# A decoder layer in nine groups of sequences (2, seven times 4, 2) in place of eight of four

## The diff under test

The groups have sizes of their own: nine groups of 2, seven times 4, and 2 sequences. Every tile slice, semaphore count and loop over sequences follows the size of the group. A body whose experts belong to a group of two takes its places from tables of their own: the first such body from `PE_ZERO` and its like, which were there before, the last from new tables (`PE_TWO` and so on for each engine). The places of all other bodies, the counts of idle products and the splitting of weights over the places have other numbers too. The products for k and v of groups 0 and 1 are written to other PSUM banks (`keys_bank`), and the load of the second expert weights is issued later.

```diff
-GROUPS = SEQS // B
+SIZES = (2,)+(4,)*7+(2,)
+GROUPS = len(SIZES)
+BASE = tuple(sum(SIZES[:g]) for g in range(GROUPS + 1))
+PAIRS = tuple(n // 2 for n in BASE)
...
-PE_AT = dict(x_t=3, q=7, kv01=8, kv23=22, k_mean=28, kv=32, den=35, out=36, cx_t=43, v1=46, x1_t=54, k=54,
-             q_x=63, scores=(8, 8, 10, 12, 13, 14, 20, 20), max_t=26, scores_t=(29, 35, 39, 40), values=(39, 40,
-             42, 42), wo=55, x2_t=62, logits=0, c_t=57, b2=62, first=3, next=0, second=0, u_t=(43, 45), ao_t=49)
+PE_AT = dict(x_t=1, q=7, kv01=8, kv23=27, k_mean=30, kv=32, den=34, out=36, cx_t=42, v1=46, x1_t=58, k=51,
+             q_x=63, scores=(8, 8, 12, 13, 14, 17, 17, 21), max_t=26, scores_t=(29, 33, 39, 40), values=(37, 40,
+             41, 41), wo=55, x2_t=63, logits=3, c_t=52, b2=63, first=1, next=0, second=0, u_t=(42, 48), ao_t=50)
+PE_TWO = dict(x_t=0, q=52, kv01=39, kv23=51, k_mean=21, kv=48, den=0, out=25, cx_t=45, v1=24, x1_t=15, k=63,
+              q_x=0, scores=(8, 10, 17, 20, 32, 33, 42, 56), max_t=49, scores_t=(2, 17, 21, 32), values=(0, 2,
+              27, 30), wo=58, x2_t=59, logits=2, c_t=48, b2=60, first=2, next=1, second=1, u_t=(21, 38),
+              ao_t=14)
...
-PE_FILL0 = dict(q=2, kv01=12, kv23=5, k_mean=1, kv=1, den=2, out=0, v1=6, k=0, x1_t=42, q_x=3)
-PE_FILL1 = dict(q=19, kv01=4, kv23=4, scores=0, max_t=0, scores_t=20, kv=2, den=0, out=0, k_mean=7, values=25,
-                wo=2, q_x=1, x2_t=6, v1=3, x1_t=1, u_t=31)
+PE_FILL0 = dict(q=4, kv01=0, kv23=7, k_mean=0, kv=1, den=2, out=0, v1=0, k=0, x1_t=31, q_x=3)
+PE_FILL1 = dict(q=13, kv01=0, kv23=0, scores=4, max_t=2, scores_t=6, kv=0, den=4, out=0, k_mean=5, values=26,
+                wo=3, q_x=0, x2_t=8, v1=2, x1_t=10, u_t=21)
...
+        def keys_bank(a, j):
+
+            if isinstance(a, int) and a < 2:
+                return ((bY, bE)[a], bH[:, 1, :])[j]
+            return bE
...
+        def toks(g):
+
+            return SIZES[g] * P
...
             swap(0)
             load_w1()
-            load_w2()
             sp.wait_ge(s["i_rows"], 6)
...
             spread_q(0)
+            load_w2()
             max_rows(0)
...
                 for h in range(HALF):
 
                     since(pe, "gelu", HALF * (n - 1) + h + 1)
                     wh, wl = w1h[:, e, h * P:(h + 1) * P], w1l[:, e, h * P:(h + 1) * P]
-                    pe.matmul(bH[:, h, :], wh, x2h[:, :], start=True, stop=False)
-                    pe.matmul(bH[:, h, :], wh, x2l[:, :], start=False, stop=False)
-                    pe.matmul(bH[:, h, :], wl, x2h[:, :], start=False, stop=True).then_inc(s["h_p"], 1)
+                    t = toks(f)
+                    pe.matmul(bH[:, h, 0:t], wh, x2h[:, 0:t], start=True, stop=False)
+                    pe.matmul(bH[:, h, 0:t], wh, x2l[:, 0:t], start=False, stop=False)
+                    pe.matmul(bH[:, h, 0:t], wl, x2h[:, 0:t], start=False, stop=True).then_inc(s["h_p"], 1)
...
-                for b in range(B):
+                for b in range(SIZES[f]):
                     o, tok = second_bank(f, e, b)[:, b * P:(b + 1) * P], slice(b * P, (b + 1) * P)
...
-                main = PE_FIRST if g is None and f is None else PE_EARLY if f is None else PE_ZERO if one is not None else PE_AT
+                main = PE_FIRST if g is None and f is None else PE_EARLY if f is None else PE_ZERO if one is not None else PE_TWO if SIZES[f] < B else PE_AT
```

More of the change, by code:

```diff
@@ new lines @@
+PE_FIRST = dict(x_t=5, q=5, kv01=11, cx_t=28, kv23=35, v1=30, k=36, k_mean=48, kv=53, den=54, out=58, x1_t=60,
+                q_x=63)
+PE_EARLY = dict(scores=(0, 0, 0, 0, 0, 0, 0, 3), max_t=1, scores_t=(4, 13, 39, 50), values=(9, 26, 39, 39),
+                u_t=(38, 63), ao_t=40, wo=41, x2_t=53)
+PE_ONE = dict(x_t=0, q=0, kv01=0, kv23=0, k_mean=7, kv=8, den=15, out=19, cx_t=24, v1=31, k=41, x1_t=42, q_x=46)
+PE_ZERO = dict(x_t=2, q=6, kv01=12, kv23=19, k_mean=24, kv=27, den=29, out=30, cx_t=44, v1=52, x1_t=62, k=56,
+               q_x=63, scores=(8, 8, 11, 11, 16, 16, 16, 17), max_t=20, scores_t=(25, 29, 32, 37), values=(32,
+               37, 40, 43), wo=59, x2_t=63, logits=4, c_t=62, b2=63, first=0, next=1, second=1, u_t=(42, 49),
+               ao_t=53)
@@ L137, in build @@
+HIGH_W = (62, 70, 84, 87, 91, 95, 111)
+LOW_W = (29, 39, 66, 75, 92, 125, 126)
+SCALE_W = (120,)
+ROWS_W = (35, 45)
 def build(nc, A, consts, where, out):
@@ L465, in _ @@
             for half in range(2):
-                two = slice(2 * half, 2 * half + 2)
+                n = SIZES[GROUPS - 1] // 2
+                two = slice(n * half, n * half + n)
                 since(sp, "end_fin", half + 1)
-                sp.dma_start(out_dram[GROUPS - 1][:, two, :], fin[:, two, :]).then_inc(s["st_out"], 16)
+                sp.dma_start(of_group(out, GROUPS - 1)[:, two, :], fin[:, two, :]).then_inc(s["st_out"], 16)
             sp.wait_ge(s["st_out"], 16 * (GROUPS + 1))
@@ L553, in low @@
                     since(pool, "hi", len(BY_SCALAR) * f + BY_SCALAR.index(e) + 1)
-                pool.tensor_tensor(gl[:, j % SPLIT_RING, :, :], g32[:, e % RING, :, :], gh[:, j % SPLIT_RING, :, :], ALU.subtract).then_inc(s["lo"], 1)
+                pool.tensor_tensor(gl[:, j % SPLIT_RING, :, 0:toks(f)], g32[:, e % RING, :, 0:toks(f)], gh[:, j % SPLIT_RING, :, 0:toks(f)], ALU.subtract).then_inc(s["lo"], 1)
             def body(f, g, a, one=None):
                 nonlocal at
-                main = POOL_FIRST if g is None and f is None else POOL_EARLY if f is None else POOL_ZERO if one is not None else POOL_AT
+                main = POOL_FIRST if g is None and f is None else POOL_EARLY if f is None else POOL_ZERO if one is not None else POOL_TWO if SIZES[f] < B else POOL_AT
                 for e in range(E):
@@ L667, in cross @@
                     since(act, "ld_mx", 2 * 16 * g)
-                    act.copy(mx_t[:, :], bA[0:2 * HEADS, 0:B * P // 2].bitcast(F16)).then_inc(s["mxt_c"], 1)
-                for pair in range(2):
+                    act.copy(mx_t[:, 0:toks(g)], bA[0:2 * HEADS, 0:toks(g) // 2].bitcast(F16)).then_inc(s["mxt_c"], 1)
+                for pair in range(SIZES[g] // 2):
                     if p == at["u"][pair]:
-                        since(act, "av_p", 2 * (2 * g + pair + 1))
-                        since(act, "u_tp", 2 * (g - 1) + pair + 1)
+                        since(act, "av_p", 2 * (PAIRS[g] + pair + 1))
+                        since(act, "u_tp", PAIRS[g])
                         act.copy(u[:, 2 * pair:2 * pair + 2, :, :].rearrange("p b r n -> p (b r n)"), values_bank(g)).then_inc(s["u"], 1)
@@ L677, in cross @@
                     since(act, "wo_p", g)
-                    act.copy(ao_t[:, :], bA).then_inc(s["ao_tc"], 1)
-                for b in range(B):
-                    n = B * g + b
+                    act.copy(ao_t[:, 0:toks(g)], bA[:, 0:toks(g)]).then_inc(s["ao_tc"], 1)
+                for b in range(SIZES[g]):
+                    n = BASE[g] + b
                     if p == at["scores_t"][b]:
@@ L722, in gelu @@
                         since(act, "y_p", n - RING + 1)
-                    act.activation(g32[:, e % RING, h, :], bH[:, h, :], ACT.Gelu, bias=b1[:, e, h:h + 1], scale=1.0 / WS).then_inc(s["gelu"], 1)
+                    act.activation(g32[:, e % RING, h, 0:toks(f)], bH[:, h, 0:toks(f)], ACT.Gelu, bias=b1[:, e, h:h + 1], scale=1.0 / WS).then_inc(s["gelu"], 1)
             def body(f, g, a, one=None):
                 nonlocal at
-                main = ACT_FIRST if g is None and f is None else ACT_EARLY if f is None else ACT_ZERO if one is not None else ACT_AT
+                main = ACT_FIRST if g is None and f is None else ACT_EARLY if f is None else ACT_ZERO if one is not None else ACT_TWO if SIZES[f] < B else ACT_AT
                 for e in range(E):
@@ L784, in linear @@
                     since(pe, "oz", a)
-                    since(pe, "u", 2 * (a - 1))
+                    since(pe, "u", PAIRS[max(a - 1, 0)])
                     since(pe, "acc_b2", a - 2)
-                    for b in range(B):
+                    for b in range(SIZES[a]):
                         m = pe.transpose(bE[:, b * P:(b + 1) * P], x[:, b, :], ident)
@@ L813, in linear @@
                     since(pe, "kg", a + 1)
-                    since(pe, "v", 2 * (a + 1))
+                    since(pe, "v", PAIRS[a + 1])
                     pe.wait_ge(s["i_ones"], 2)
-                    for b in range(B):
+                    for b in range(SIZES[a]):
                         m = pe.matmul(bE[:, b:b + 1], kg[:, b, :], mean_col[:, :], start=True, stop=True)
@@ L844, in entry @@
                     pe.wait_ge(s["ld_cx"], 16 * (a + 1))
-                    since(pe, "prob", B * a)
-                    for b in range(B):
+                    since(pe, "prob", BASE[a])
+                    for b in range(SIZES[a]):
                         m = pe.transpose(bC[:, b * CTX:(b + 1) * CTX], cx[:, b, :], ident[0:CTX, 0:CTX])
@@ L890, in cross @@
```

(38 more changed lines are left out.)

281 lines of the change are left out of this document (139 added, 142 removed).

## What the kernel has to compute

```python
def reference(x, ctx_1024, ...):
    x = _layernorm(x + _L0_attn_ref(x, ...))                    # linear attention, with a residual and norm of its own
    x = _layernorm(x + _L0_xattn_ref(x, ctx_1024, ctx_1024, ...))
    x = _layernorm(x + _L0_ffn_ref(x, ...))

# linear attention
q = gelu(x @ Wq.T + bq) + 0.21; k = gelu(x @ Wk.T + bk) + 0.21; v = x @ Wv.T + bv
z = 1.0 / (einsum('bhnd,bhd->bhn', qh, kh.mean(axis=2)) + 1e-06)
kv = einsum('bhnd,bhne->bhde', rope(kh) * scale, vh * scale)
out = einsum('bhnd,bhde->bhne', rope(qh), kv) * z[..., None]

# cross-attention
attn = softmax(einsum('bhqd,bhkd->bhqk', Q, K) / sqrt(8)); out = einsum('bhqk,bhkd->bhqd', attn, V) @ Wo + bo

# experts: every token goes through all 16, weighted by c (zero outside its top 4)
hmid = gelu(x @ w1e + b1e); acc = acc + (hmid @ w2e + b2e) * ce[:, None]
```

## The kernel as it stood

| | us |
|---|---|
| time, median of 3 runs | 613.41 (612.04 to 615.21) |
| the profiled execution, time | 610.56 |
| its span in the trace | 608.6 |
| TensorE (PE) busy in it | 573.3 (94%) |
| VectorE (DVE) | 445.2 (73%) |
| ScalarE (ACT) | 404.2 (66%) |
| GpSimd (POOL) | 314.0 (52%) |

### Its profile

One profiled execution on the slowest core, in us unless ns is written; L12 is line 12 of the kernel. 1 busy time (PEld: TensorE's weight loads), 2 busy tenths in 40 slices (PEclk: granted clock), 3 DMA queues, 4 the chain that ended last, 5 costly groups with the idle time before them and its releaser, 6 DMA issues. The chain is left out here.

```text
span 608.6 us, 17220 instructions
## 1 busy us (share of the span) xinstructions
PE 573.3 (94%) x6780; PEld 411.7 (68%) x6780; DVE 445.2 (73%) x1504; ACT 404.2 (66%) x520; POOL 314.0 (52%) x199
## 2 busy tenths in 40 slices
PE   7988889999999999999999999999999989899994
PEld 3534646777677767787687867786687756676664
DVE  2646678667887789788787888789878887276456
ACT  3326566876579665976589566975588657966661
POOL 6446425464357535754456445834566436255553
PEclk9998989999999999999999999999999999999998
DMA  5940120001100120003000220003000110000000
GB/s 114 265 128 20 30 80 11 21 13 29 46 22 2 46 72 11 13 3 91 29 20 3 57 64 20 3 18 102 2 22 3 34 57 4 3 19 1 2 18 18
DMA packets 31607, 23.08 MB, mean 38 GB/s; under 512 B 2808, under 2 KB 30216, under 8 KB 31528
## 3 DMA queue, kind: packets, MB, share of 16 engines
q1 hardware_dynamic: 30089, 20.78, 11.5%
q0 software_dynamic: 352, 0.43, 0.5%
q10 hardware_dynamic: 1087, 0.77, 0.5%
HBM read 13.90 MB, written 5.46 MB: 32 GB/s over the span
## 5 line engine op out<-in xcount | busy, mean ns | idle before, releaser
L554 POOL TENSOR_TENSOR gl<-g,gh 128x1024 f16<-128x1024 f32 x96 | 204.1, 2135 | 172.4 <-ACT gh L712 105.8
L723 ACT ACTIVATE g<-ps,b 128x512 f32<-128x512 f32 x256 | 168.6, 686 | 88.7 <-PE ps L1010 87.3
L1379 DVE SCALAR_TENSOR_TENSOR acc<-ps,cw,acc 128x128 f32<-128x128 f32 x448 | 126.0, 345 | 65.9 <-PE ps L1031 49.3
L1029 PE MATMUL ps<-w2h,gh 128*128 128x128 f16 x768 | 133.6, 219 | 1.9 <-DVE acc L1379 1.5
L1031 PE MATMUL ps<-w2h,gl 128*128 128x128 f16 x768 | 133.4, 219 | 0.0
L1030 PE MATMUL ps<-w2l,gh 128*128 128x128 f16 x768 | 133.4, 219 | 0.0
L1008 PE MATMUL ps<-x2h,w1h 128*128 128x512 f16 x256 | 98.1, 383 | 4.5 <-ACT g L723 4.5
L1009 PE MATMUL ps<-x2l,w1h 128*128 128x512 f16 x256 | 97.4, 380 | 0.0
L1010 PE MATMUL ps<-x2h,w1l 128*128 128x512 f16 x256 | 97.3, 380 | 0.0
L1029 PEld LDWEIGHTS ps<-w2h,gh 128*128 128x128 f16 x768 | 75.1, 98 | 18.1 <-issue 10.8
L1030 PEld LDWEIGHTS ps<-w2l,gh 128*128 128x128 f16 x768 | 75.1, 98 | 5.4 <-issue 1.6
(11 more groups left out here) (190 smaller groups left out, 893.6 us busy)
## 6 DMA issues: line engine op xcount, KB each, us to landing
q_rep<-q_parts SPq DMA_DIRECT2D x24, 128.0 KB
x<-in_x SPq DMA_DIRECT2D x8, 256.0 KB, 3.3
q_swap<-q SPq DMA_DIRECT2D x16, 128.0 KB, 2.1
w_stage<-in_L_ffn_w SPq DMA_DIRECT2D x1, 2048.0 KB, 9.9
q_parts<-qx SPq DMA_DIRECT2D x16, 128.0 KB, 2.1
k_rep<-k_parts SPq DMA_DIRECT2D x24, 77.0 KB
out<-fin SPq DMA_DIRECT2D x7, 256.0 KB, 2.4
g<-in_L_ffn_w SPq DMA_DIRECT2D x6, 256.0 KB, 5.5
```

What stands on the lines that cost most here:

```text
L554: pool.tensor_tensor(gl[:, j % SPLIT_RING, :, :], g32[:, e % RING, :, :], gh[:, j % SPLIT_RING, :, :], ALU.subtract).then_inc(s["lo"], 1)
L723: act.activation(g32[:, e % RING, h, :], bH[:, h, :], ACT.Gelu, bias=b1[:, e, h:h + 1], scale=1.0 / WS).then_inc(s["gelu"], 1)
L1029: pe.matmul(o, ghb, w2h[:, j, h, :], start=(h == 0), stop=False)
L1379: m = dve.scalar_tensor_tensor(out=(acc_all if e == E - 1 else acc)[:, b, :], in0=second_bank(f, e)[:, b * P:(b + 1) * P], scalar=cw[:, b, ...
```

## On the chip

Change in run time: +1.3%.

The changed kernel takes 621.41 us (616.98 to 623.38, 4 runs) where the kernel before takes 613.6: 1.0133 times as long, 95% interval 1.0095 to 1.0171. The change makes it 1.3% slower.

What follows compares the result with a forecast made beforehand. TensorE was taken to bound the kernel from 87.4 us on, after about 85 us without experts. Head -18, moved attentions +8, small bodies +3 and +2, tail -1 summed to -6 us: 607 us, range 596 to 618.

Steps and rivals of the forecast that it cites:

- 3 us lost in the first small body: First small body: 25 us of experts against 17 us of attentions, whose chain hardly fits into 42 us; 3 us lost.
- the 42 us that were meant to hold it: First small body: the time into which the chain of the attentions was said hardly to fit.
- the idle products of the head: Head before the change: idle products fill TensorE's time, 35.6 us of its 72.52 busy.
- to fall from 85 to 67 us: Head, before any expert can run: with half of group 0 it takes 67 us, a gain of 18.
- half of the serial steps: Head: four of eight 794 ns reductions and two of four 1,874 ns exponentials go, and vector operations get narrower.
- The last small group was to cost 2 us: Last small body: less for ScalarE and GpSimd to hide behind, half-width products gain less than half; 2 us lost.
- 1 us of a shorter tail: End of the kernel: the tail, about 10 us before, gives back 1 us.
- 67.4 for a full body: Full body: experts of four sequences at 50 us and both attentions at 17 us make about 67.4 us.
- The 8 us: Bodies: half a group of attentions leaves the head and adds 8 us of TensorE inside bodies.
- The time that was named for the slower side, 621 us: Whole kernel: small head gain and small bodies losing 5 us more than counted give 621 us; slower had chance 0.2.
- the 9 us named there: Head, slower side: loads and weight splits, which do not shrink, hold it, so it gives only 9 us.

## Looking back

### Why the prediction was wrong

**The main cause.** The kernel became slower by 1.3% because the first small group loses more in its body than it saves ahead of it. The part before any expert runs shrank from 84.7 to 71.3 us. The body that holds the experts of the first group shrank only from 67.0 to 58.3 us, although its experts have half the work: together 22.1 us for two sequences fewer, which cost 33 us in a steady body (65.9 us for four), so that 10.9 us were lost. The rest of the kernel nearly cancels: the five bodies behind it gained 5.8 us and the end lost 5.7. With the small group at the front alone, and 30 sequences in all, the kernel took 589.75 us; with it at the end alone 582.18 us, for the same work. The small groups are not the whole: with eight groups of four, the former tables for the start and everything else of the change, the kernel took 615.84 us, 0.8% more than before.

**The step that failed: 3 us lost in the first small body.** The prediction counted 25 us of experts and 17 us of attentions on TensorE and added 3 us, because the chain of the attentions would hardly fit into 42 us. The body took 58.3, so that 16 us were lost there. The products were sized nearly right: at the full rate they make about 43.2 us (an estimate: 47.8 us of work, less half of the 9.2 us that were worked at 1.2 in place of 2.4 GHz). TensorE was without work for 10.5 us (2.3 in the first body before), and by the same estimate the clock cost about 4.6 us.

The chain of four sequences stays whole, while the experts that filled its gaps are halved. The prediction had counted TensorE's work alone, but ScalarE too was busy for 40.8 us of this body, nearly all of the 42 us that were meant to hold it. That steps outside TensorE set this body is shown by two runs that kept all of its products. With 6.0 us taken out of the exponentials and the score maxima of its cross-attention the body took 55.4 us; with six table loads of ScalarE (7.7 us) taken out, 54.8. No single link holds it: each of the two gave back half or less, and with the loads gone a wait of 2.2 us for a sum on VectorE stood in the way. How the 10.5 us divide among the links was not settled, and other places for the steps of this body were not tried.

**The clock.** Nothing in the prediction priced TensorE's clock, though the idle products of the head stood in its rows. Where TensorE had little work between its waits (2.3 us of work in 4.7 us ahead of the first fall), the granted rate fell from 2.4 to 1.2 GHz for parts of the first body (mean 0.91 of the full rate, 0.97 before). With 12 us of products left out the mean was 0.67 and the body took 64.0 us, 5.7 longer; with 5.1 us of idle products put in it was 0.97. The Trainium skill, "TensorE: Matmul & The Clock Gate", Part 1, says that the gate sets the rate by how busy the engine has been of late; the 0.67 with fewer products and the 0.97 with idle products added agree with it. The clock and the waits hang together: with the table loads gone the longer of the two stretches at 1.2 GHz did not come, and 2.6 of the 3.5 us that this gave were shorter work of TensorE. That is one trace: the same body, unchanged, had a mean clock of 0.91 and took 58.3 us in one kernel, and 0.94 and 57.6 us in another. To hold the clock by idle products did not pay: the body took 59.6 us, as these took time and met waits of their own.

**The head.** It was to fall from 85 to 67 us and fell to 71.3, a gain of 13.4 in place of 18. The direction was right; that half of the serial steps is the cause was argued and not tested. Two things that came with the change may have cost part of the difference: with groups of four and the former tables, but the other banks for k and v and the later weight load, the head took 88.2 us in place of 84.7 (87.9 in the kernel with the small group at the end alone, which has the same head), at a granted clock of 0.94 in place of 0.98. Which of the two makes it, and what they cost in the head of 71.3 us, was not tried.

**The end.** The last small group was to cost 2 us less 1 us of a shorter tail; the end lost 5.7 us. Of these, 3.5 had nothing to do with the size of the group: the new place of the router put a VectorE operation of 0.17 us beside a GpSimd subtraction, where it took 2.10 us and held up a sum that TensorE waited for 3.0 us. With the router of that body back at its former place the kernel took 617.89 us and the body 56.9 in place of 60.4. The 2.2 us that are left stand against the 1 us that was forecast. The meeting is also why the small group at the end seemed free when set against eight groups of four with the new places: these met the same 2.1 us twice, and their last two bodies took 5.9 us more than before. The Trainium skill, "GPSIMD Engine Reference", 1. Specifications, says that GpSimd shares its interfaces to SBUF with VectorE and contends with VectorE operations in a 2-port mode or with two inputs in SBUF. The 2.10 us beside a subtraction of 2.12 us fits that, while which mode that operation, which has one input, ran in is not in the trace.

**What was left out.** The bodies in the middle became 5.8 us shorter. Four of the five took 65.9 us in place of about 66.7, by their new places (with groups of four and the new places all five took 65.9); the one right behind the small body took 64.2, and its 1.7 us come with the small group. The prediction had taken 67.4 for a full body and gave the places nothing.

The forecast sum, -18 + 8 + 3 + 2 - 1 = -6 us, reads with the measured terms: -13.4 + 8 + 16.3 + 5.7 - 5.8, about +11. The 8 us, half a group of attentions that moves into the bodies, stands as forecast; no run measured it alone. The time that was named for the slower side, 621 us, was met by luck: the head gained more than the 9 us named there, and the first body lost far more.

### What to carry to other kernels

A smaller first group shortens the start (13.4 us here), and then its work as filler is missing where the next group's chain of full length runs: before splitting, compare the length of that chain with the products left beside it, not the sum of the products. When work is moved among bodies, look in the trace for short operations that became long: one of 0.17 us that took 2.10 was worth 3.5 us here. Taking work from TensorE between waits can cost time, as its clock may fall: 12 us of products less made a body 5.7 us longer here, at a mean clock of 0.67 in place of 0.91.

### What the runs showed of the hardware that was not expected

- Fewer products made a body slower: 471 matmuls at a mean granted clock of 0.67 took 49.85 us of TensorE, 613 at 0.91 took 47.79.
- A VectorE operation on 128x4 elements took 2.10 us, not 0.17, while GpSimd subtracted 128x1024 elements in 2.12 us. It did so all ten times that it met this subtraction, and took 0.17 us the other 76 times.
- The same head, unchanged in seven kernels, took 71.2 to 74.1 us: 71.2 to 72.8 at a granted clock of 0.93, 73.5 to 74.1 at 0.84 to 0.86. Two of the kernels above differ by up to 3 us in their spans for that alone, so bodies were compared and not spans.
